# Full attention: one key tile's value product in three 16-bit products instead of one in 32 bit

### Which function is being tuned?

```python
qk = (x @ W_qk + b_qk).reshape(b, s, H, D_HEAD, 2)
q, k = qk[..., 0], qk[..., 1]
v = (x @ W_v + b_v).reshape(b, s, H, D_HEAD)
sim = jnp.einsum('bihd,bjhd->bhij', q, k) * scale
attn = jax.nn.softmax(sim, axis=-1)
o = jnp.einsum('bhij,bjhd->bihd', attn, v)
```

### Which lines change?

For key tile 2 of each unit, ScalarE copies the exponentials to 16 bit (Eh) and GpSimd subtracts for the rest (El); ScalarE and VectorE do the same with the tile's values (Vh, Vl). TensorE multiplies Vh·Eh, Vl·Eh and Vh·El in 16 bit, for both halves of the queries, in place of the 32-bit product. The product moves from after `rows(n, 0)` to after `values(u, 4)`, and what frees E's tiles for the next unit follows the new order.

```diff
+        SPLIT = 2
+        ORDER = (0, 1, 3, 4, SPLIT, 5, 6, 7)
...
+        def taken(u, t):
+
+            return KT * u + ORDER.index(t) + 1
...
+                def split_values(u):
+
+                    s = u % 2
+                    pe.wait_ge(e_hi, u + 1)
+                    pe.wait_ge(v_lo, u + 1)
+                    for i, (v, e) in enumerate(((Vh, Eh), (Vl, Eh), (Vh, El))):
+                        if e is El:
+                            pe.wait_ge(e_lo, u + 1)
+                        for a in range(2):
+                            ins = nc.tensor.matmul(psO[s][DB * a:DB * (a + 1), :], v[:, s, :], e[:, a * HALF:(a + 1) * HALF],
+                                                   start=False, stop=False)
+                    ins.then_inc(value_done, 1)
...
-                    values(u, 2)
                     for t in range(4, KT):
...
                         values(u, t - 1)
+                        if t == 5:
+                            split_values(u)
...
-                    wait(act, value_done, KT * (u - 1) + t + 1)
+                    if u:
+                        act.wait_ge(value_done, taken(u - 1, t))
+                    if t == SPLIT:
+                        wait(act, e_lo, u)
...
+                def exp_hi(u):
+                    act.wait_ge(exp_done, half_no(u, SPLIT, 1) + 1)
+                    nc.scalar.activation(Eh[:], E[:, SPLIT, :], ACT.Copy).then_inc(e_hi, 1)
...
+                    nc.scalar.activation(Vh[:, u % 2], Vb[:, batch(u) % 2, SPLIT, head(u), :], ACT.Copy).then_inc(v_hi, 1)
...
                     exp(u, 2)
+                    exp_hi(u)
...
                     if more:
                         low(n, 1)
+                    dve.wait_ge(v_copied, u + 1)
+                    dve.wait_ge(v_hi, u + 1)
+                    V_.tensor_tensor(Vl[:, u % 2], V[:, u % 2, SPLIT, :], Vh[:, u % 2], ALU.subtract).then_inc(v_lo, 1)
                     if u:
                         norm(u - 1)
...
+                    for t in range(2, KT):
+                        if not last:
                             add_tile(pool, G, u, t)
+                        if t == SPLIT:
+                            pool.wait_ge(e_hi, u + 1)
+                            if u:
+                                pool.wait_ge(value_done, taken(u - 1, SPLIT))
+                            G.tensor_tensor(El[:], E[:, SPLIT, :], Eh[:], ALU.subtract).then_inc(e_lo, 1)
```

More of the change, by code:

```diff
@@ L2179, in full_heads @@
         Es = sb("Es", [P, S])
+        Eh, El = sb("Eh", [P, S], F16), sb("El", [P, S], F16)
+        Vh, Vl = sb("Vh", [P, 2, DB], F16), sb("Vl", [P, 2, DB], F16)
         rden = sb("rden", [P, HALF])
@@ L2196, in full_heads @@
         scores_done, exp_done, value_done, summed = sem("scores_done"), sem("exp_done"), sem("value_done"), sem("summed")
+        e_hi, e_lo, v_hi, v_lo = sem("e_hi"), sem("e_lo"), sem("v_hi"), sem("v_lo")
         gathered, added = [sem(f"gathered{i}") for i in range(LSETS)], sem("added")
@@ L2633, in unit @@
                             late.scatter(nc, pool, t, k)
-                    if not last:
-                        for t in range(2, KT):
+                    for t in range(2, KT):
+                        if not last:
                             add_tile(pool, G, u, t)
+                        if t == SPLIT:
[3 more added lines that the diff above has]
+                            G.tensor_tensor(El[:], E[:, SPLIT, :], Eh[:], ALU.subtract).then_inc(e_lo, 1)
                 G.memset(ones[:], 1.0).then_inc(set_up, 1)
```

### What did one profiled run look like?

The page is one execution under the profiler, slowest core; times in us unless marked ns, Lnnn a source line. Parts: engine busy times, 40 slices in busy tenths (PEclk is TensorE's granted clock), DMA queues, the critical chain, the costliest instruction groups (busy, mean ns, idle before and its releaser), DMA issues. The chain is left out here.

```text
span 1678.3 us, 35608 instructions
## 1 busy us (share of the span) xinstructions
PE 1359.9 (81%) x11891; PEld 751.1 (45%) x11891; DVE 1297.7 (77%) x2579; ACT 1017.6 (61%) x2320; POOL 1127.8 (67%) x903
## 2 busy tenths in 40 slices
PE   4658888742499984999999999999999998669991
PEld 2336666642489871222223322322222222469991
DVE  5979999858378674788778888888887888658783
ACT  1259999823378772576655665556655665367770
POOL 5567777553775174788778887878887885280755
PEclk9889999955699996999999999999999999789996
DMA  5326000022798751111100110111011011358992
GB/s 150 86 65 192 25 0 0 0 106 78 240 315 276 223 182 40 29 26 25 26 22 17 26 26 17 26 29 26 20 38 26 14 25 51 119 157 259 299 286 76
DMA packets 102268, 152.86 MB, mean 91 GB/s; under 512 B 25080, under 2 KB 70648, under 8 KB 101624
## 3 DMA queue, kind: packets, MB, share of 16 engines
q1 hardware_dynamic: 77816, 117.92, 24.1%
q0 software_dynamic: 8192, 16.79, 3.2%
q10 hardware_dynamic: 16128, 16.46, 2.8%
HBM read 89.22 MB, written 35.55 MB: 74 GB/s over the span
## 5 line engine op out<-in xcount | busy, mean ns | idle before, releaser
L2226 POOL TENSOR_TENSOR bh_Es<-bh_Es,bh_E 128x1024 f32<-128x1024 f32 x186 | 461.6, 2482 | 37.8 <-ACT bh_E L2433 19.5
L2433 ACT ACTIVATE bh_E<-bh_psS 128x512 f32<-128x512 f32 x512 | 277.0, 594 | 195.1 <-PE bh_psS L2306 191.7
L2330 PE MATMUL bh_psO<-bh_E,bh_V 128*64 128x512 f32 x1024 | 275.2, 616 | 0.0
L2520 DVE TENSOR_REDUCE bh_Mx<-bh_psA 128x1 f32<-128x512 f32 x352 | 233.1, 686 | 24.1 <-PE bh_psA L2285 15.9
L2301 PE MATMUL bh_psS<-bh_QH,bh_KH 128*128 128x512 f16 x512 | 192.9, 387 | 7.1 <-ACT bh_E L2433 3.3
L2306 PE MATMUL bh_psS<-bh_QL,bh_K 128*128 128x512 f16 x512 | 190.7, 383 | 5.3 <-ACT bh_QL L2424 1.8
L461 POOL TENSOR_TENSOR a_Qx<-band_Q,band_headm 128x1024 f16<-128x1024 f16 x64 | 121.1, 1892 | 58.9 <-PE a_psS L622 58.9
L496 ACT ACTIVATE a_E<-a_psS,a_nb 128x128 f32<-128x128 f32 x512 | 148.6, 401 | 8.3 <-DVE a_nb L535 8.3
L2223 POOL TENSOR_TENSOR bh_Es<-bh_E 128x1024 f32<-128x1024 f32 x31 | 73.0, 2354 | 81.9 <-ACT bh_E L2433 79.3
L2514 DVE SCALAR_TENSOR_TENSOR bh_QL<-bh_psA,full_bkq,bh_KH 128x512 f16<-128x512 f32 x64 | 48.0, 750 | 100.3 <-ACT bh_KH L2417 88.1
L2520 DVE TENSOR_REDUCE bh_Mx<-bh_psO 128x1 f32<-128x512 f32 x160 | 109.7, 685 | 18.8 <-PE bh_psA L2285 18.4
(11 more groups left out here) (454 smaller groups left out, 4208.8 us busy)
## 6 DMA issues: line engine op xcount, KB each, us to landing
f1m_wbuf<-scratch_wblk SPq DMA_DIRECT2D x53, 514.0 KB
f2m_wbuf<-scratch_wblk SPq DMA_DIRECT2D x50, 514.0 KB
bh_QH<-bh_KH SPq DMA_DIRECT2D x64, 128.0 KB
f1m_xs<-scratch_xs SPq DMA_DIRECT2D x53, 128.0 KB, 4.9
scratch_y<-f1m_ysb ACTq DMA_DIRECT2D x53, 128.0 KB
f2m_xs<-scratch_xs SPq DMA_DIRECT2D x53, 128.0 KB, 4.4
scratch_y<-f2m_ysb ACTq DMA_DIRECT2D x53, 128.0 KB
bh_K<-bh_KH SPq DMA_DIRECT2D x32, 128.0 KB
```

The lines of the kernel that those rows point to most:

```text
L2226: engine.tensor_tensor(Es[:], Es[:], E[:, t, :], ALU.add).then_inc(summed, 1)
L2330: ins = nc.tensor.matmul(psO[s][DB * a:DB * (a + 1), :], V[:, s, t, :], E[:, t, a * HALF:(a + 1) * HALF], start=(t == 0), stop=(t == KT - 1))
L2433: nc.scalar.activation(E[:, t, a * HALF:(a + 1) * HALF], score_bank(u, t, a)[:], ACT.Exp, scale=SCALE_B).then_inc(exp_done, 1)
L2520: V_.tensor_reduce(Mx[:, i // 2, i % 2:i % 2 + 1], row_bank(u % 2, i), AX_X, ALU.max).then_inc(max_done, 1)
```

### How fast was the old version?

| | |
|---|---|
| time, median of 3 (range) | 1680.99 us (1674.74 to 1681.62) |
| profiled execution, its time and its span | 1680.39 us, 1678.3 us |
| granted TensorE clock, mean of the span | 0.93 |
| 672 to 1440 us, most of full attention, 768 us: busy PE, DVE, ACT, POOL | 721.77, 635.62, 463.50, 603.00 us |
| the same stretch: granted clock | 1.00 |
| value products in 32 bit (L2330), 1024 records, busy | 275.2 us |
| sum over tiles on GpSimd (L2226), 128x1024, mean of one | 2482 ns |
| ScalarE 16-bit copy of 64x1024 (L2440), 128x512 exponentials (L2433), mean of one | 1055 ns, 594 ns |
| VectorE 128x512 with a 16-bit result (L2514), a 128x16 reduction (L2522), one each | 0.75 us, 0.17 us |

### What was predicted before the run?

TensorE was taken to bound full attention, busy 721.77 of 768 us. 0.64 + 0.17 = 0.81 us a unit, 25 us over 31 units, some 5 us absorbed, gave 1701 us, between 1688 and 1714.

### Did it help?

Slower: a run takes 2.8% more time than it did.

| | before | after |
|---|---|---|
| time, median | 1678.76 us (4 runs, 1674.74 to 1681.62) | 1725.63 us (4 runs, 1722.93 to 1730.21) |
| ratio, 95% interval | | 1.0283 [1.0262, 1.0303] |
| span of the profiled execution | 1678.3 us | 1721.8 us |
| first to last reciprocal of the denominators, 31 intervals | 745.28 us | 790.92 us |
| the first nine intervals, most with little other work | 208.48 us | 215.63 us |

The kernel is 46.9 us slower by the medians. The two profiled executions differ by 43.5 us, and between their first and their last reciprocal by 45.6 us, so the loss lies in full attention. An interval here runs from the start of one of VectorE's 32 reciprocals to the start of the next; the order of work repeats once in each.

The account below looks back on a forecast made before the run.

Parts of the forecast that it names:

- the 16-bit product is cheaper by itself: On TensorE, key tile 2: three pairs of 16-bit products take about 0.64 us, the 32-bit product 1.01 us.
- work taken away between row tiles 0 and 1: TensorE's old product place: row tile 1 waits for VectorE, so removing 1.01 us starts nothing earlier; TensorE idles instead.
- the products are added in full at their new place: After tile 4, TensorE and reductions are paced alike, about 1.3 us a row tile; nearly all 0.64 us is added.
- Vl stands on the chain: VectorE's subtraction for Vl, ahead of the reciprocal on the chain to row tile 1: estimated 0.17 us more.
- 0.64 + 0.17 = 0.81 us a unit: Full attention: the three pairs after tile 4 plus Vl's subtraction, 25 us over 31 units.
- some 5 us of it is absorbed: Of the 25 us over 31 units, some 5 us vanishes where TensorE waits for reductions anyway.
- GpSimd gains about 2.4 us a unit: GpSimd in full attention: 77 us more on 603 of 768 us; claimed to fit.
- may delay the denominators in the units that scatter: GpSimd's added work, about 2.4 us a unit, might delay denominators there; no time was given for the delay.
- 603 of 768 us: GpSimd's time in full attention before the change, on which the prediction said 77 us more fits.

### Why was the prediction right on TensorE and wrong on GpSimd?

The 46.9 us have two main causes of about the same size: the new place of the value product, and GpSimd's subtraction. The steps from the kernel before to the changed one were measured each by itself. With the three 16-bit products at the old place and GpSimd's subtraction left out, the kernel took 1685.59 us against 1679.48 us before. Moving the products behind tile 4's brought it to 1706.18 us: **20.6 us for the place**. Adding GpSimd's subtraction brought it to 1725.63 us: **19.4 us for the subtraction**. (These steps make 46.1 us, as the kernel before took 1679.48 us beside the first two and 1678.76 us beside the changed one.) The first 6.1 us hold the small subtraction for Vl on VectorE's path: 0.14 us in each of 31 intervals, and about 1.5 us once, where it waits for a sum of GpSimd. The subtraction on GpSimd was not run at the old place, so its price is known for the new place only.

**Right: the 16-bit product is cheaper by itself, 0.64 against 1.01 us.** The trace has 0.65 us for the three pairs, both halves at once.

**Right: work taken away between row tiles 0 and 1 (the scores for the next unit's row maxima) gives nothing back.** VectorE's first maximum sets row tile 1. TensorE idled there for 1.25 us; with a whole 32-bit product put back into that time, beside the new ones, the kernel took 1723.14 us and was not slower. With the old 32-bit product moved and nothing split, it took 1706.49 us, 27 us more than before.

**Right for the light units: the products are added in full at their new place, and Vl stands on the chain.** I said 0.64 + 0.17 = 0.81 us a unit; a light unit grew from 22.85 to 23.63 us, 0.78 us, of which Vl is 0.13.

**Slightly wrong: "some 5 us of it is absorbed" by TensorE's waits for reductions.** No such wait took any: in a light unit 0.65 us went straight through. TensorE's wait of 0.38 us ahead of row tile 7 was in the light unit both before and after, because later products also made the later maxima late. The 32-bit product, moved alone, was added in full there as well: 0.87 us a light unit, which is what a second product right behind a first one takes. What can absorb it is a wait that the prediction did not name here, TensorE's for GpSimd's sum: in a unit that scatters, with the 32-bit product moved alone, that wait shrank from 1.63 to 0.77 us and the interval stayed at 24.20 us. That 0.65 us times 31 gives the measured 20 us is in part luck, as less in the units that scatter stood against more in other heavy ones, several of them at a lower granted clock.

**Wrong, and the step that broke the forecast: "GpSimd gains about 2.4 us a unit; it fits, but may delay the denominators in the units that scatter", priced at nothing in the sum.** Its length was close (2.13 us), and the light units did not feel it. But it cost 19.4 us by the medians. Between the first and the last reciprocal of two profiled executions, with and without it, the difference is 14.7 us, and it came in two ways:

- In the six units that scatter, GpSimd sets the denominators. Cutting the subtraction there alone took 8.2 us out of those six intervals, 1.4 to 1.9 us out of each of four and 0.5 and 0.7 us out of the others. The rows were there before: in just those four TensorE already waited 1.13 to 1.79 us for the sum, and such a wait passes most of the further work on. The whole kernel gained only 4.7 us by that cut; in its profiled execution the intervals of other heavy units were 4.7 us longer.
- In the other heavy units GpSimd's work moved onto VectorE's own. One operation of VectorE that reads two tensors from SBUF went from 1.66 to 2.74 us, on an engine with no idle time between there and the next reciprocal; without the subtraction it took 1.22 us. In another unit an addition took 2.72 us and not 0.69, in a third a cast of 8 columns 2.00 us and not 0.17. These three intervals were 5.4 us longer than without the subtraction. Three more were 1.2 us longer because TensorE waited for GpSimd's sum there too. All sixteen together were 6.4 us longer. In the light units the first of these operations was held up as well, 1.65 us against 1.21, and their time stayed at 23.64 us: a hold-up costs only where the engine has no idle time behind it.

GpSimd's busy time, 603 of 768 us, was read as room. That share is an average, and it says nothing on when the engine is busy. The Trainium skill, "SBUF — State Buffer", section Who interferes with whom, states that a VectorE instruction with two SBUF inputs contends with a GpSimd instruction that reads SBUF, and that the later one blocks until the first has ended. The rows agree: a 0.21 us subtraction took 2.42 us when a GpSimd sum had begun 0.03 us before it, and where VectorE's operation came first it took 1.22 us and the sum 3.19 instead of 2.36. One pair does not fit: in the changed kernel's trace the sum again had a start of 0.03 us, and VectorE's subtraction took 0.22 us all the same and the sum 2.46. So a start this small does not tell which one waits. And the cast that took 2.00 us reads one tensor only, so looking at operations with two inputs was not enough here.

**Not foreseen: the clock.** In several heavy units the two waits around row tile 0 now follow each other, 1.56 and 1.68 us in one of them, and TensorE's granted clock fell to its lower level, 1.2 GHz, for some us: that interval took 28.84 us at a mean of 0.88, and 26.19 us at 1.00 with the old 32-bit product put into the gap. Another took 27.70 us at 0.94, and 26.19 at 1.00. In the changed kernel's trace the granted clock is below 1.00 in eight of the 31 intervals, before only in the last. Over the whole kernel the extra product gained only 2.5 and 3.4 us in two pairs of kernels, little beyond what runs differ by, and it did not bring the clock back everywhere. So what this gap costs through the clock is small; what the clock costs in all, inside the 20.6 and the 19.4 us, was not measured by itself.

### What carries over to other kernels?

Before work is moved or made cheaper, look at what the instruction behind it waits for: if that is another engine, as here, nothing is saved, and the same work put where its own engine sets the pace costs its full length. Before an engine "with room" gets more, go through the heavy stretches one by one: who waits for it already, and which VectorE operations its new and its later work will now lie on. A tiny operation on a critical chain is dear if it can be held up by a long one of a neighbour.

### What did the runs show of the hardware that was not expected?

- A VectorE and a GpSimd operation that start within 0.03 us of each other went either way: 0.22 us (and the sum 2.46 instead of 2.36) in one execution, 2.42 us in another. The reciprocal behind it came 2.2 us later in the second.
- A cast of 128x8 on VectorE took 2.00 us and not 0.17 while a subtraction of GpSimd ran that had begun 0.16 us before it.
- 1.01 us of 32-bit products more in each of 31 units, 31 us of TensorE work, changed the time by -2.5 and -3.4 us.
